# Edge scores of a sparse attention layer: 48 of 128 columns by one-hot products instead of 32, with row one-hots and value tiles spread between them

## What was changed

The picked columns are 48 instead of 32 (`KE`), in 6 unrolled groups of 8 instead of 8 groups of 4 in a loop; 80 columns are gathered instead of 96. A one-hot instruction now covers both kinds (row and column number) of 8 columns, 2048 elements. The three parts of k go through TensorE in one matmul with 96 columns and are summed on VectorE. The row one-hots are built by one instruction a column, spread over the groups. The adds into `X`, the value tiles and `oh8` also stand between the groups, and ScalarE's and TensorE's preparation of a group stands two groups ahead. The one-hots and the split q and k take other places in memory, so the loads of `w1s`, `w2s` and `w2` wait for the end of the picks.

```diff
-    KE = EC // 4
-    GE = 4
+    KE = EC * 3 // 8
+    GE = 8
...
+        qkp, o = at("qkp", [P, TB, 2, 3, QK], BF16, o)
+        bc16, o = at("bc16", [P, 2, 2, GE * P], F16, o)
+        qkrest, o = at("qkrest", [P, 2, 2, 2, QK], F32, o)
+        q_sb, o = at("q_sb", [P, 2, GE, QK], F32, o)
+        k_sb, o = at("k_sb", [P, GE, QK], F32, o)
+        qkprod, o = at("qkprod", [P, GE, QK], F32, o)
+        iota16, o = at("iota16", [P, P], F16, o)
+        r_i, o = at("r_i", [P, 2, EC], I32, o)
...
-        oht, o = at("oht", [P, 2, 2, TB, GE * P], BF16, o)
-        qkp, o = at("qkp", [P, 3, TB, 2, QK], BF16, o)
-        bc16, o = at("bc16", [P, NG, 2, GE * P], F16, o)
-        qkrest, o = at("qkrest", [P, 2, 2, 2, QK], F32, o)
-        qkprod, o = at("qkprod", [P, GE, QK], F32, o)
+        oht, o = at("oht", [P, 2, 2, TB, GE * P], BF16, base1)
...
+        def values_at(g):
+
+            return range(g * NT // CH // NG, (g + 1) * NT // CH // NG)
+
+        def bc_bank(n):
+
+            return 6 if n >= GE else 6 + n % 2
...
-            sp.wait_ge(s["xg_in_psum"], 2)
+            sp.wait_ge(s["picks_over"], 1)
             sp.dma_start(w1s[:], sW1).then_inc(s["ffn_loaded"], 16)
...
-            for n in range(2 * NG):
-                act.wait_ge(s["bc_in_psum"], 2 + n + 1)
-                act.copy(bc16[:, n // 2, :, (n % 2) * 2 * P:(n % 2 + 1) * 2 * P].rearrange("p a (c e) -> p c a e", c=2),
-                         PS[:, 2 + n % 2, :].rearrange("p (c a e) -> p c a e", c=2, a=2)).then_inc(s["bc_copied"], 1)
+            def bc_copy(g, f):
+
+                n = g * (GE // 2) + f
+                act.wait_ge(s["bc_in_psum"], 3 + n)
+                if f == 0:
+                    after(act, s["oht_ready"], g - 1)
+                act.copy(bc16[:, g % 2, :, f * 2 * P:(f + 1) * 2 * P].rearrange("p a (c e) -> p c a e", c=2),
+                         PS[:, bc_bank(n), :].rearrange("p (c a e) -> p c a e", c=2, a=2)).then_inc(s["bc_copied"], 1)
+
+            act.wait_ge(s["ident_made"], 3)
+            act.copy(iota16[:], iota_row[:]).then_inc(s["bc_copied"], 1)
+            for g in range(2):
+                for f in range(GE // 2):
+                    bc_copy(g, f)
             for g in range(NG):
+                if g + 2 < NG:
+                    for f in range(GE // 2):
+                        bc_copy(g + 2, f)
 
                 act.wait_ge(s["pairs_in_psum"], g + 1)
-                act.activation(qkrest[:, g % 2].rearrange("p t a d -> p (t a d)"), PS[:, 4 + 2 * (g % 2), 0:GE * QK],
+                after(act, s["dots_done"], g - 1)
+                act.activation(q_sb[:, g % 2].rearrange("p c d -> p (c d)"), PS[:, 3 * (g % 2), 0:GE * QK],
                                ACT.Copy, scale=float(QK) ** -0.5).then_inc(s["q_picked"], 1)
...
-            for b in range(B):
-                dve.tensor_tensor(X[:, tiles_of(b), :], X[:, tiles_of(b), :], xg[:], ALU.add).then_inc(s["enc_ready"], 1)
-
-            for c in range(NT // CH):
+            def value_add(c):
                 dve.wait_ge(s["value_in_psum"], c + 1)
                 dve.tensor_tensor(value[:, c * CW:(c + 1) * CW].rearrange("p (t d) -> p t d", t=CH),
-                                  PS[:, 4 + c % 4, :].rearrange("p (t d) -> p t d", t=CH),
+                                  PS[:, 7, :].rearrange("p (t d) -> p t d", t=CH),
                                   spread(wvb_sb[:].unsqueeze(1), 1, CH), ALU.add).then_inc(s["value_ready"], 1)
 
-            ln = Drained(dve)
-
-            def pick(g, slot):
-                for kind in range(2):
-                    for t in range(TB):
-                        i = dve.tensor_scalar(oht[:, slot, kind, t:t + 1, :], bc16[:, bass.ds(g, 1), kind, :],
-                                              iota_col[:, t:t + 1], None, ALU.is_equal)
+            def pick(g):
+                dve.wait_ge(s["bc_copied"], 3 + (g + 1) * (GE // 2))
+                for t in range(TB):
+                    i = dve.tensor_scalar(oht[:, g % 2, :, t, :], bc16[:, g % 2], iota_col[:, t:t + 1], None, ALU.is_equal)
                 i.then_inc(s["oht_ready"], 1)
 
-            def dots(g, slot):
-
+            def dots(g):
+
+                dve.wait_ge(s["pairs_in_psum"], g + 1)
+                for b in range(2):
+                    i = dve.tensor_reduce(k_sb[:, 4 * b:4 * b + 4, :],
+                                          PS[:, 3 * (g % 2) + 1 + b, 0:12 * QK].rearrange("p (c k d) -> p c d k", c=4, k=3),
+                                          AX, ALU.add)
+                ds.mark(i)
                 dve.wait_ge(s["q_picked"], g + 1)
-                ln.done(dve.tensor_tensor(qkprod[:], qkrest[:, slot].rearrange("p t a d -> p (t a) d"),
-                                          PS[:, 5 + 2 * slot, 0:GE * QK].rearrange("p (c d) -> p c d", c=GE), ALU.mult)
-                        .then_inc(s["dots_done"], 1))
-                dve.reduce_sum(gathered[:, bass.ds(g * GE, GE)], qkprod[:], AX)
-                dve.drain()
-
-            QUARTER = EC // 4
-
-            def row_onehots(q):
-
-                j = bass.ds(q * QUARTER, QUARTER)
-                dve.tensor_tensor(onehot[:, j, :], spread(iota_row[:].unsqueeze(1), 1, QUARTER),
-                                  spread(r_f[:, 0, j].unsqueeze(2), 2, P), ALU.is_equal).then_inc(s["onehot_ready"], 1)
-
-            dve.wait_ge(s["bc_copied"], 2 + 4)
-            pick(0, 0)
-            pick(1, 1)
-            dve.wait_ge(s["bc_copied"], 2 + 2 * NG)
-            for k in range(2):
-
-                dve.wait_ge(s[f"scores_stored{k}"], 16 * TB // 2)
-            with dve.Fori(0, NG // 2 - 1) as it:
-                for slot in range(2):
-                    dots(it * 2 + slot, slot)
-                    pick(it * 2 + slot + 2, slot)
-                row_onehots(it)
-            dots(NG - 2, 0)
-            dots(NG - 1, 1)
+                ds.wait()
+                dve.tensor_tensor(qkprod[:], q_sb[:, g % 2], k_sb[:], ALU.mult).then_inc(s["dots_done"], 1)
+                dve.wait_ge(s["dots_done"], g + 1)
+                ds.mark(dve.reduce_sum(gathered[:, g * GE:(g + 1) * GE], qkprod[:], AX))
+
+            def row_onehots(j0, j1):
+
+                for j in range(j0, j1):
+                    i = dve.tensor_scalar(onehot[:, j, :], iota16[:], r_f[:, 0, j:j + 1], None, ALU.is_equal)
+                i.then_inc(s["onehot_ready"], 1)
+
+            pick(0)
+            pick(1)
+            for g in range(NG):
+                if g < B:
+                    dve.tensor_tensor(X[:, tiles_of(g), :], X[:, tiles_of(g), :], xg[:], ALU.add).then_inc(s["enc_ready"], 1)
+                if g == B:
+                    ds.mark(dve.tensor_tensor(oh8[:], spread(iota_row[:, 0:TB].unsqueeze(1), 1, EC),
+                                              spread(r_f[:, 1, :].unsqueeze(2), 2, TB), ALU.is_equal))
+                if g == 0:
+                    dve.wait_ge(s["scores_stored0"], 16 * TB // 2)
+                    dve.wait_ge(s["scores_stored1"], 16 * TB // 2)
+                row_onehots(g * EC // NG, (g + 1) * EC // NG)
+                for c in values_at(g):
+                    value_add(c)
+                dots(g)
+                if g + 2 < NG:
+                    pick(g + 2)
+            ds.wait()
             dve.engine_nop().then_inc(s["picks_over"], 1)
-            row_onehots(NG // 2 - 1)
-            ds.done(dve.tensor_tensor(oh8[:], spread(iota_row[:, 0:TB].unsqueeze(1), 1, EC),
-                                      spread(r_f[:, 1, :].unsqueeze(2), 2, TB), ALU.is_equal))
...
-            for n in range(2 * NG):
+            def bc_fill(g, f):
+
+                n = g * (GE // 2) + f
                 if n < 2:
-                    pe.wait_ge(s["qkp_split"], TB // 2 - 1 + n)
+                    pe.wait_ge(s["qkp_split"], TB // 2)
+                    pe.wait_ge(s["scores_copied"], 4 + NPIECE)
+                elif n < GE:
+                    pe.wait_ge(s["bc_copied"], 3 + n - 1)
                 else:
-                    pe.wait_ge(s["bc_copied"], 2 + n - 1)
+                    pe.wait_ge(s["bc_copied"], 3 + n)
                 for c in range(2):
                     k = 2 * n + c
-                    m = pe.matmul(PS[:, 2 + n % 2, c * 2 * P:(c + 1) * 2 * P], spread(ident_r[:, k:k + 1], 1, P), ek_r[:],
+                    m = pe.matmul(PS[:, bc_bank(n), c * 2 * P:(c + 1) * 2 * P], spread(ident_r[:, k:k + 1], 1, P), ek_r[:],
                                   start=True, stop=True)
                 m.then_inc(s["bc_in_psum"], 1)
 
-            for c in range(NT // CH):
-                pe.wait_ge(s["scores_copied"], 4 + NPIECE)
-                if c >= 4:
-                    pe.wait_ge(s["value_ready"], c - 3)
+            def value_step(c):
+                after(pe, s["value_ready"], c)
                 for t in range(CH):
                     tile = c * CH + t
-                    m = pe.matmul(PS[:, 4 + c % 4, t * P:(t + 1) * P], xT[:, tile * P:(tile + 1) * P], wv_sb[:],
```

(61 more changed lines are left out.)

## The program it belongs to

```python
enc = xg[0] + dense                     # 4 x 1024 x 128
q = enc @ wq                            # 1024 x 32 of batch 0 is used below
k = enc @ wk
scores = jnp.einsum('bid,bjd->bij', q, k) / jnp.sqrt(jnp.float32(WQK_DIM))
data = scores[0]                        # 1024 x 1024
contrib = adj_vals * data[adj_rows, adj_cols]
A_raw = jax.ops.segment_sum(contrib, adj_rows, num_segments=n)
alpha = jax.nn.softmax(A_raw)
value = dense @ wv_w + wv_b
xl = alpha[:, None] * value
wei = jax.nn.sigmoid(-xl)
sw = wei * wei
xo = xl * 2 * sw + 2 * enc * (1 - sw)
# ... then layer norm, top-2 routing over 8 experts, a shared expert, layer norm
```

## The kernel as it stood

| what | before |
|---|---|
| median of 3 runs | 672.78 us (672.5 to 674.27) |
| the profiled execution's own time | 672.22 us |
| its span in the profile | 670.5 us |
| PE (TensorE matmul) busy | 464.4 us, 69% |
| DVE (VectorE) busy | 349.1 us, 52% |
| ACT (ScalarE) busy | 240.6 us, 36% |
| POOL (GpSimd) busy | 239.0 us, 36% |
| first gather starts / last gather starts | 139.9 / 275.1 us |
| the 96 gathers, busy | 107.2 us |

### One profiled run, no edit

How to read it: one execution, slowest core, us unless ns; L and a number is a source line. 1 busy time by engine, 2 the same in 40 slices (tenths; PEclk the granted TensorE clock), 3 DMA queues, 4 the chain that set the end, 5 groups by cost and what they waited for, 6 DMA issues and landing times.

```text
span 670.5 us, 13064 instructions
## 1 busy us (share of the span) xinstructions
PE 464.4 (69%) x4416; PEld 388.7 (58%) x4416; DVE 349.1 (52%) x1381; ACT 240.6 (36%) x661; POOL 239.0 (36%) x251
## 2 busy tenths in 40 slices
PE   2599998967766301015797959886988899997700
PEld 2377575457766301013687649874688887897600
DVE  4965613064999702267467176665136670118525
ACT  2425431542000000123373526537255365465501
POOL 2000000057778877405003530067035450067071
PEclk9769999967877755557797969989899799999955
DMA  8680000480000000004243326543138584387211
GB/s 230 182 226 1 1 0 1 182 226 1 5 2 0 0 0 1 0 0 142 77 132 114 116 65 190 148 135 112 56 111 219 144 224 123 104 234 203 72 47 47
DMA packets 76235, 64.95 MB, mean 97 GB/s; under 512 B 10673, under 2 KB 61066, under 8 KB 76178
## 3 DMA queue, kind: packets, MB, share of 16 engines
q1 hardware_dynamic: 52242, 47.64, 24.7%
q0 software_dynamic: 7168, 8.45, 4.9%
q10 hardware_dynamic: 16768, 8.13, 4.3%
HBM read 41.64 MB, written 22.55 MB: 96 GB/s over the span
## 4 chain that ended last, share of the span: by engine, by line
PE 36%; DVE 22%; POOL 19%; issue 11%; ACT 5%; DMA 4%; SPq 1%; POOLq 0%; ACTq 0%; DVEq 0%
POOL gathered L590 16%; PE PS L1765 6%; PE PS L1776 5%; PE PS L1748 5%; PE PS L1737 3%; POOL yg L618 3%; PE PS L1535 2%; DVE sh L1311 2%; PE PS L1487 2%; DVE st L1175 2%; DMA scores<-dstage 2%; DVE newton L1191 1%; DVE root L1193 1%; DVE newton L1192 1%; ACT fin L837 1%
## 5 line engine op out<-in xcount | busy, mean ns | idle before, releaser
L590 POOL DMA_INDIRECT gathered<-scores,idx x96 | 107.2, 1117 | 120.8 <-DMA scores<-dstage 91.8
L827 ACT ACTIVATE gT<-PS,biasT 128x128 f32<-128x128 f32 x368 | 103.8, 368 | 68.8 <-PE PS L1765 68.6
L1765 PE MATMUL PS<-xsT,w1t 128*128 128x128 f32 x736 | 105.3, 289 | 18.4 <-issue 15.5
L606 POOL DMA_INDIRECT sorted<-X,pos_i x64 | 64.3, 1004 | 133.5 <-DVE pos_i L1274 115.2
L1765 PEld LDWEIGHTS PS<-xsT,w1t 128*128 128x128 f32 x736 | 95.8, 203 | 23.5 <-issue 23.3
L618 POOL DMA_INDIRECT yg<-result,pos_i x64 | 61.4, 960 | 116.2 <-DMA result<-yt 59.6
L1776 PE MATMUL PS<-w,gT 128*128 x736 | 99.2, 280 | 0.5 <-ACT gT L827 0.5
L1776 PEld LDWEIGHTS PS<-w,gT 128*128 128x128 f32 x736 | 91.8, 197 | 0.8 <-issue 0.7
L1301 DVE COPY yt<-PS 128x256 f32<-128x256 f32 (+1 forms) x48 | 19.8, 412 | 73.2 <-PE PS L1776 70.7
L1663 PE MATMUL PS<-qkp,oht 128*128 128x32 bf16 x1536 | 40.6, 180 | 19.8 <-DVE oht L1110 19.8
L1663 PEld LDWEIGHTS PS<-qkp,oht 128*128 128x128 bf16 x1536 | 39.9, 99 | 20.5 <-issue 20.5
(11 more groups left out here) (272 smaller groups left out, 721.5 us busy)
## 6 DMA issues: line engine op xcount, KB each, us to landing
w1t<-in_L_ffn_W_dram SPq DMA_DIRECT2D x92, 256.0 KB, 3.2
xs<-sorted SPq DMA_DIRECT2D x44, 128.0 KB, 2.3
result<-yt ACTq DMA_DIRECT2D x44, 128.0 KB
scores<-dstage SPq DMA_DIRECT2D x8, 512.0 KB, 2.6
sorted<-zeros SPq DMA_DIRECT2D x2, 1472.0 KB, 12.9
x<-in_L_attn_dense_dram SPq DMA_DIRECT2D x4, 512.0 KB, 6.9
w<-in_L_ffn_W_dram SPq DMA_DIRECT2D x8, 256.0 KB
out_dram<-fin ACTq DMA_DIRECT2D x8, 256.0 KB, 2.5
```

What stands on the lines that cost most here:

```text
L590: pool.indirect_dma_start(gathered[:, j:j + 1], None, table, bass.IndirectOffsetOnAxis(ap=idx[:, j:j + 1], axis=0))\
L606: pool.indirect_dma_start(sorted_dram[p].ap(), bass.IndirectOffsetOnAxis(ap=pos_i[:, k, t:t + 1], axis=0), X[:, t, :], None).then_inc(s[f" ...
L827: i = act.activation(gT[:, n % 3, f, :], PS[:, up_bank("tile", n), f * P:(f + 1) * P], ACT.Gelu, bias=biasT[:, f, n:n + 1])
L1765: m = pe.matmul(PS[:, up_bank("tile", n), f * P:(f + 1) * P], w1t[:, n % WS, f * P:(f + 1) * P], xsT[:, g % 2, n - PAIRS[g][0], :], start= ...
```

## Measured

The edit saved 3.8% of the run time.

The changed kernel takes 647.54 us (median of 4 runs, 647.01 to 648.91), against 673.21 us for the kernel before (4 runs, 672.5 to 674.27). The ratio is 0.9621, 95% interval 0.96 to 0.9641. The profiled execution took 647.81 us, with a span of 646.1 us.

What follows compares the result with a forecast made beforehand. GpSimd's gathers were taken to bind from 139.9 to 277.4 us; 20 us for fewer gathers plus about 14 less some 3 gave about 31, less 1 to 2: 672.8 - 30 = 643 us, 635 to 655 in 8 of 10 cases.

Steps and rivals of the forecast that it cites:

- The gathers bind the stage before: From 139.9 to 277.4 us GpSimd's gathers bind, holding 55.9% of the chain of waits between 120 and 310 us.
- 16 gathers fewer are worth 16 x 1.25 = 20 us: In the gather stretch, each gather taken away saves 0.95 us plus 0.30 us of issue, 20 us for 16.
- Cutting the four wide row one-hot instructions returns 14 us: Four gathers beside 4.41 us VectorE instructions take 4.49 instead of 0.95 us; short instructions should return about 14 us.
- Gathers lose about 3 us beside the wider picks: Pick instructions become four times as wide, and gathers beside them were expected to lose some 3 us.
- VectorE ends its part at 233 to 240 us, just ahead of the gathers: VectorE starts near 149 us; picks and row one-hots take 61 to 68 us, other work about 23; gathers end near 245.
- TensorE's load a group was put at 11 us against VectorE's 14: In the pick groups, TensorE needs about 11 us a group against VectorE's 14, from 192 matmuls in 4.96 us.
- The slower case: Picks at twice 0.31 us per 512 elements total 119 us; stage ends near 290, kernel near 685 us; slower: chance 0.03.
- 1 to 2 us off because the weight loads run beside the last gather: The last gather lands beside 2.5 MB of loads that wait for the picks, taking 1 to 2 us off the gain.
- The later stages only shift: Stages after the normalisation, which moves from 296.17 to about 265 us, were expected only to shift.

## Afterwards

### Why the prediction was right, and where one step missed

The kernel got 25.7 us faster (673.21 to 647.54 us), because the gathers of the edge stage need 30.9 us less and they set the stage's end before. Two things made them shorter: 16 gathers fewer (19.2 us when they alone were put back), and no wide VectorE instruction for the row one-hots that holds gathers up (13.5 us when the wide ones alone were put back). 30 us were predicted (643 us, range 635 to 655). About 5 us were given back, because VectorE's picks came to an end after the gathers. A pick is the way of a column that is not gathered: VectorE builds one-hot matrices, TensorE multiplies them with q and k, and VectorE forms the dot products. The two profiles add up:

| stretch | before, us | after, us | difference |
|---|---|---|---|
| to the first gather | 139.91 | 141.61 | +1.70 |
| first gather to last gather (starts) | 135.19 | 104.31 | -30.88 |
| last gather to the last multiply of gathered columns | 2.32 | 6.45 | +4.13 |
| from there to the sum of the row products | 2.65 | 3.83 | +1.18 |
| from there to the end of the span | 390.43 | 389.90 | -0.53 |
| span | 670.5 | 646.1 | -24.4 |

Point by point:

- **The gathers bind the stage before: right.** VectorE waited 15.94 us for the last one. With only VectorE's instructions changed so that gathers were no longer held up, and the same 96 gathers, the kernel before took 656.46 us against 674.0 us, and still waited 15.96 us for the last one.
- **16 gathers fewer are worth 16 x 1.25 = 20 us: right.** The changed kernel with 96 gathers again took 660.47 us instead of 647.54 us; its gathers took 19.2 us longer (123.5 against 104.3 us, first start to last).
- **Cutting the four wide row one-hot instructions returns 14 us: right.** Doing this alone in the kernel before, with the short ones behind the picks, shortened its gathers by 13.9 us (135.2 to 121.3 us). Putting wide ones back into the changed kernel lengthened them by 13.5 us (104.3 to 117.8 us) and gave 655.11 us; a gather beside a wide instruction of 3.08 us took 3.83 us. The Trainium skill says of this, in "SBUF — State Buffer", section "SBUF: two separate sides", that a VectorE instruction with two SBUF inputs and a GpSimd operation that reads SBUF exclude each other for the whole instruction; the 3.83 us agree with it. That the length, and not also the form of the instruction, is what counts was not tested by itself.
- **Gathers lose about 3 us beside the wider picks: right in all, less so in its parts.** The 80 gathers were busy for 81.2 us, 5.4 us more than 80 x 0.948. Before, the gathers outside the four wide instructions had lost 2.3 us, so 3.0 us came on top. Of the 5.4 us, four gathers of 1.49 us make 2.2 us, three beside VectorE's adds into `X` and one beside the comparison for `oh8`, all of 1.21 us; most of the rest is the picks, beside which a gather took 1.02 us, and the first of a row of picks up to 1.41 us. The gathers needed 30.9 us less in all, and 31 were predicted.
- **VectorE ends its part at 233 to 240 us, just ahead of the gathers: wrong, and this is the step that missed.** It ended at 247.6 us. Its work was even less than estimated: the 48 picks were busy for 32.2 us and the 128 row one-hots for 21.7 us, 54 us where 61 to 68 were assumed. What the sum lacked were waits for TensorE: 9.11, 7.82 and 1.29 us for the products of a group, and twice 2.17 us for its second value tile. TensorE's load a group was put at 11 us against VectorE's 14 and so taken for hidden. The load was right (10.7 us in a group), but not the overlap. There is one bank of PSUM, the memory that TensorE writes to, for the value tiles, and the third and the sixth group have two of them: the second tile's product waits for VectorE's add of the first, and this add stands in VectorE's order behind other work, the picks of the group after and the row one-hots in the third, the row one-hots in the sixth. So TensorE starts such a group 10.43 or 4.91 us late, and VectorE then waits for it. With one value tile a group, and the last two behind the picks, the picks ended at 229.4 us and the kernel took 643.03 us, against 647.54 us and the 643 us forecast. The picks were late by 8 to 15 us against the forecast, and the kernel lost only 5 us by it, because the gathers would have held VectorE until about 248.2 us in any case.
- **The slower case, picks that cost twice as much an element: did not come.** Eight picks of 2048 elements took 5.38 us, 0.67 us each, for four times the elements of one that took 0.31 us. By these two, 0.19 of the 0.31 us was fixed, a little more than the 0.04 to 0.17 us allowed, and the picks were cheaper than the 35 to 54 us of the forecast. The sum for this case (a stage that ends near 290 us) was itself too low: it left out the row one-hots, 14 to 26 us by the forecast's own figures. The Trainium skill, in "VectorE: DVE Perf Modes", section "The perf-mode tier table", has 693 ns for one such instruction on 2048 16-bit elements in its fastest mode; with 0.67 us from one to the next the trace is within 5% of it.
- **1 to 2 us off because the weight loads run beside the last gather: did not happen.** They began at 247.71 us, after the last gather was issued, were over by about 258 us and not by 255, and nobody waited for them: the first transposes began at 273.56 us, behind VectorE's normalisation, which began at 272.3 us and not at about 265 us: it moved with the stage, by 23.9 us. In the variant with one value tile a group the loads ran beside gathers, and two of these took 0.94 us.
- **The later stages only shift: right.** From the sum of the row products to the end it was 390.4 us before and 389.9 us after; in the four other kernels 386.7 to 391.0 us.

One thing stays open: the first gather starts 1.7 us later. Between 50 and 60 us, in code that the change leaves alone, TensorE was granted 0.98 of its full clock before and 0.85 after (1.00 in the variant of the kernel before, 0.83 to 0.88 in the three variants of the changed one). Half speed, 1.2 of 2.4 GHz, thus lasted a little longer in the changed family; why, and whether it makes up all of the 1.7 us, no run shows.

### What to carry to other kernels

When one engine's chain of small operations sets the end of a stage, look for the few that take several times the median, and for the instruction of another engine that runs beside them: cutting four such instructions into short ones saved 13.9 us of gathers here, where taking away 16 of the 96 gathers saved 19.2 us. When two engines hand work to each other in fixed order, the sum of each one's work doesn't give the end; go through the order of both for a buffer that is used twice within one round, for its second use waits for whatever the other engine does first. And once the bound has moved, a microsecond won on the old bound is worth nothing until the new one follows.

### What the runs showed of the hardware that was not expected

- 128 separate one-hot instructions of 128 elements took 21.47 us, 0.168 us each, against 17.7 us for the four wide ones (4.41 to 4.47 us each): cutting cost VectorE only 0.03 us a column, and gathers beside them took 0.94 to 0.96 us.
- What a gather loses depends on the single instruction beside it, not on how busy VectorE is. With VectorE fully busy a gather took 0.95 us beside row one-hots of 0.17 us, 1.02 us (the first of a row up to 1.48 us) beside picks of 0.67 us, up to 1.96 us beside two-input instructions of 1.0 to 1.2 us, 3.83 us beside 3.08 us and up to 4.75 us beside 4.4 us. In the six traces, 40 gathers began while a VectorE instruction that reads two SBUF tiles had more than 0.15 us to go; 39 of them ended 0.81 or 0.82 us after that instruction. The one that did not had begun together with it.
- Length is not all. Beside VectorE's adds of the value tiles, 0.68 us long and with one input in PSUM, 23 gathers began with 0.15 to 0.66 us of the add to go, and all took 0.94 or 0.95 us.
